# A mixture-of-experts block on one core: expert 0's first tile filled from ten token tiles, turned before the last ranks, with the next weights asked for at that tile's end

**Profiler page.** The page is one execution under the profiler, slowest core; times in us unless marked ns, Lnnn a source line. Parts: engine busy times, 40 slices in busy tenths (PEclk is TensorE's granted clock), DMA queues, the critical chain, the costliest instruction groups (busy, mean ns, idle before and its releaser), DMA issues.

```text
span 532.7 us, 10825 instructions
## 1 busy us (share of the span) xinstructions
PE 480.4 (90%) x3439; PEld 445.2 (84%) x3440; DVE 325.6 (61%) x816; ACT 264.9 (50%) x586; POOL 203.6 (38%) x207
## 2 busy tenths in 40 slices
PE   1988989999998299999999999999999999999970
PEld 0555777787787199999999999999999999999960
DVE  4695776786876366466467467468458458444440
ACT  2445576566565264364465465455355355443430
POOL 6396544558776651124124024024033033033032
PEclk9999999999999679999999999999999999999995
DMA  8930000009011439226226225225325320120111
GB/s 275 341 122 1 1 0 2 2 21 355 22 41 62 175 118 348 74 45 201 76 46 186 93 47 172 102 45 174 104 45 171 108 45 10 34 45 12 29 23 15
DMA packets 18977, 50.45 MB, mean 95 GB/s; under 512 B 3520, under 2 KB 11584, under 8 KB 15616
## 3 DMA queue, kind: packets, MB, share of 16 engines
q1 hardware_dynamic: 8288, 19.87, 11.0%
q10 hardware_dynamic: 3168, 19.82, 10.8%
q0 software_dynamic: 7488, 10.35, 9.9%
HBM read 33.94 MB, written 16.62 MB: 95 GB/s over the span
## 4 chain that ended last, share of the span: by engine, by line
PE 72%; DVE 8%; issue 7%; POOL 6%; DMA 2%; ACT 2%; DVEq 0%; POOLq 0%; SPq 0%; ACTq 0%
PE ps L1068 39%; PE ps L1078 19%; PE ps L957 3%; PE ps L921 3%; PE ps L1091 2%; PE ps L1056 2%; PE ps L873 2%; POOL xs L486 1%; DVE mx L1255 1%; POOL p_sb L472 1%; DVE s_sb L1240 1%; PE ps L892 1%; POOL x_all L518 1%; DMA x_all<-in_x 1%; PE ps L832 1%
## 5 line engine op out<-in xcount | busy, mean ns | idle before, releaser
L1068 PE MATMUL ps<-xt,w_hi 128*128 128x288 f32 x1024 | 199.4, 299 | 1.3 <-issue 0.7
L571 POOL DMA_INDIRECT out<-y,idx x48 | 74.9, 1560 | 240.3 <-DVE y L1472 232.3
L1068 PEld LDWEIGHTS ps<-xt,w_hi 128*128 128x128 f32 x1024 | 156.6, 190 | 1.8 <-issue 1.8
L1078 PE MATMUL ps<-ht,w_hi 128*128 128x288 f32 x512 | 120.2, 295 | 0.8 <-DVE ht L1458 0.8
L1068 PE MATMUL ps<-xt,w_lo 128*128 128x288 f32 x512 | 110.2, 297 | 0.0
L1453 DVE TENSOR_TENSOR hid<-sg,ps 128x288 f32<-128x288 f32 x128 | 57.9, 452 | 71.0 <-ACT sg L745 70.8
L745 ACT ACTIVATE sg<-ps 128x288 f32<-128x288 f32 x128 | 52.8, 412 | 94.4 <-PE ps L1068 94.3
L1078 PEld LDWEIGHTS ps<-ht,w_hi 128*128 128x128 f32 x512 | 88.4, 188 | 1.0 <-DVE ht L1458 1.0
L1068 PEld LDWEIGHTS ps<-xt,w_lo 128*128 128x128 f32 x512 | 82.8, 190 | 0.0
L1458 DVE TENSOR_TENSOR ht<-hid,ht 128x288 fp32r<-128x288 f32 x128 | 58.3, 456 | 39.0 <-ACT ht L749 36.9
L749 ACT CAST ht<-hid 128x288 fp32r<-128x288 f32 x128 | 55.5, 434 | 42.0 <-DVE hid L1453 42.0
(11 more groups left out here) (154 smaller groups left out, 601.5 us busy)
## 6 DMA issues: line engine op xcount, KB each, us to landing
w_raw<-in_wg_t ACTq DMA_DIRECT2D x6, 1024.0 KB, 4.9
w_raw<-in_wu_t ACTq DMA_DIRECT2D x6, 1024.0 KB, 4.8
w_raw<-in_wd_t ACTq DMA_DIRECT2D x6, 1024.0 KB, 5.1
xs_t<-xs SPq DMA_DIRECT2D x17, 297.0 KB, 2.9
xs<-pad_rows SPq DMA_DIRECT2D x12, 297.0 KB, 9.4
x_all<-in_x SPq DMA_DIRECT2D x4, 512.0 KB, 7.2
w_raw<-in_wg_t SPq DMA_DIRECT2D x2, 1024.0 KB, 6.1
w_raw<-in_wu_t SPq DMA_DIRECT2D x2, 1024.0 KB, 9.1
```

Of the source, the lines that this page charges most:

```text
L571: pool.indirect_dma_start(out_rows, bass.IndirectOffsetOnAxis(ap=idx[0:TC, c:c + 1], axis=0), y[0:TC, c, :], None, bounds_check=NTOK - 1, ...
L1068: mm = pe.matmul(ps[2 * (i % 2) + m][:, 0:TR], lhsT=w[:, m, k * FI + i * P:k * FI + (i + 1) * P], rhs=xt[:, part, k, :], start=(k == 0 and ...
L1078: mm = pe.matmul(ps[4 + c][:, 0:TR], lhsT=w[:, 2, j * D + c * P:j * D + (c + 1) * P], rhs=ht[:, part, j, :], start=(j == 0 and part == 0 a ...
```

**Old kernel.**

- median of 3 runs: 534.05 us (532.93 to 534.76)
- the profiled execution: 534.25 us, span 532.7 us
- TensorE busy: 480.4 us, 90% of the span
- VectorE, ScalarE, GpSimd busy: 325.6, 264.9, 203.6 us
- granted clock, mean: 0.975
- granted clock in 170 to 175, 175 to 180, 180 to 190 us: 1.00, 0.81, 0.50
- granted clock in 190 to 195, 195 to 200 us: 0.82, 1.00
- chain that ended last: PE 72%, DVE 8%, issue 7%, POOL 6%

**Task.**

```python
x = x + tanh(g_xattn[0]) * attention(layernorm(x), ctx, ctx, mask)
xf = layernorm(x).reshape(-1, 256)                     # 2048 tokens
logits = xf @ gate_w.T                                 # (2048, 8)
top_v, top_i = top_k(logits, 2); probs = softmax(top_v)
combine = einsum('tk,tke->et', probs, one_hot(top_i, 8))
for e in range(8):                                     # scan over the experts
    hidden = silu(xf @ wg[e].T) * (xf @ wu[e].T)
    out += combine[e][:, None] * (hidden @ wd[e].T)
x = x + tanh(g_ffn[0]) * out.reshape(x.shape)
```

**Modification.** Expert 0's first tile is filled from token tiles 0 to 9 alone. TensorE counts expert 0's rows among those ten tiles (column E_COL); VectorE makes `short`, what is missing of 288, and adds it to the row numbers of all later rows of expert 0 (in tiles 10 and 11 through `rank`, in 12 to 15 through `region0`) and to its count, so that later rows begin behind the first tile and the gap keeps its padding. The load of tile 0 now waits for the scatters of those ten tiles, and stands ahead of the second output store. The scatters of tile 9 are issued ahead of the scale of tile 14. TensorE turns tile 0 ahead of the last ranks, which go to another bank; ScalarE takes the upper half ahead of the last exponentials, VectorE the lower half ahead of the last ranks and placing. The tables and the meta data of tile 0 are made inside tile 0, behind its first step. The weights of expert 2 are asked for behind the last step of tile 0 instead of behind steps 3, 5 and 7.

```diff
@@ -205,7 +206,6 @@
         pool_go = sem("pool_go")
         dve_go = sem("dve_go")
-        sp_go = sem("sp_go")
         pool_c = sem("pool_c")
         dve_c = sem("dve_c")
         act_c = sem("act_c")
...
@@ -340,26 +341,22 @@
                 for i in range(1, MIN_TILES):
                     sp.dma_start(tile_of(e * REGION + i * TR), pads).then_inc(early_pads, 16)
+            def load_rows(row, t):
+                if not isinstance(t, int) or t > 0:
+                    sp.wait_ge(xs_free, t + 1)
+                sp.dma_start(xs_t[0:TC, :, :], tile_of(row)).then_inc(in_xs, 16)
             for b in range(B):
+                if b == B - 1:
+                    sp.wait_ge(rows_sent[0], SENT[0])
+                    load_rows(0, 0)
                 sp.wait_ge(x2_done, (b + 1) * TPB)
                 sp.dma_start(out_v[:, b, :, :], x_all[:, b * TPB:(b + 1) * TPB, :]).then_inc(out_init, 16)
                 if b == 0:
                     sp.wait_ge(split_lo, 6)
                     load_weights(1)
-            def load_rows(row, t):
-                if not isinstance(t, int) or t > 0:
-                    sp.wait_ge(xs_free, t + 1)
-                sp.dma_start(xs_t[0:TC, :, :], tile_of(row)).then_inc(in_xs, 16)
-            for n in range(2):
-                sp.wait_ge(rows_sent[n], SENT[n])
             sp.wait_ge(rows_there, 1)
-            sp.wait_ge(rows_there, sp.value_load(need_i[0:1, 0:1], min_val=1, max_val=2))
-            sp.sem_inc(sp_go, 1)
-            load_rows(0, 0)
-            sp.wait_ge(rows_there, 2)
             sp.wait_ge(tab_done, 1)
             load_rows(TR, 1)
@@ -485,7 +482,7 @@
                 for k in range(2):
                     pool.indirect_dma_start(xs, bass.IndirectOffsetOnAxis(ap=slot[:, k, t:t + 1], axis=0),
                                             xrow[:, k, t, :], None)\
-                        .then_inc(rows_sent[max(0, t // GT - (NG - 3))], 16)
+                        .then_inc(rows_sent[0 if t < FIRST_TILES else 1], 16)
             def scale(t, u):
@@ -551,8 +548,8 @@
             send(GT + 3)
             scale(NT - 3, 1)
             send(2 * GT)
+            send(2 * GT + 1)
             scale(NT - 2, 0)
-            send(2 * GT + 1)
             scale(NT - 1, 1)
             for t in range(2 * GT + 2, NT):
                 send(t)
@@ -733,12 +730,15 @@
                     normalise2(t, t % 2)
                 route_t(t, t % 2)
                 copy_rows(t, t % 2)
-            chances(NG - 1)
             def upper_x(t, k):
                 act.wait_ge(xt_ps, 2 * t + (k + 1))
                 act.copy(xt[:, 0, k, :], ps[6 + k][:, 0:TR]).then_inc(xt_hi, 1)
+            for k in range(KC):
+                upper_x(0, k)
+            chances(NG - 1)
             def silu(t, i):
                 act.wait_ge(gu_ps, IC * t + (i + 1))
@@ -791,8 +791,12 @@
                         y_back(t)
                     if i == 4 and not first:
                         weigh(t, before)
-                    if load and i in (3, 5, 7):
+                    if load and not first and i in (3, 5, 7):
                         next_weight(split[0], (i - 3) // 2)
+                if load and first:
+                    act.wait_ge(xt_ps, 2 * KC)
+                    for k in range(3):
+                        next_weight(split[0], k)
             def expert_rest(e):
                 n = act.value_load(n_i[0:1, bass.ds(e, 1)], min_val=MIN_TILES, max_val=EXPERT_TILES)
...
@@ -898,18 +900,22 @@
                     pe.wait_ge(ot_done, 2 * t)
                 transpose2(ps[7][:, D:2 * D], o_n[:, u, :]).then_inc(ot_ps, 1)
-            def ranks(j):
+            def ranks(j, bank, early=False):
                 pe.wait_ge(sel_done, j + 1)
                 if not isinstance(j, int) or j > 0:
                     pe.wait_ge(slot_done, j)
                 flat = sel[:, :, :].rearrange("p t e -> p (t e)")
-                pe.matmul(ps[2][:, R_COL:R_COL + GT * NE], lhsT=tri[:, :], rhs=flat, start=True, stop=True)
+                if early:
+                    for n in range(FIRST_TILES % GT + 1):
+                        pe.matmul(bank[:, E_COL:E_COL + NE], lhsT=ones_b[:, :], rhs=sel[:, n - 1, :] if n else cum[:, :],
+                                  start=(n == 0), stop=(n == FIRST_TILES % GT))
+                pe.matmul(bank[:, R_COL:R_COL + GT * NE], lhsT=tri[:, :], rhs=flat, start=True, stop=True)
                 for n in range(1, GT):
-                    pe.matmul(ps[2][:, R_COL + n * NE:R_COL + GT * NE], lhsT=ones_b[:, :],
+                    pe.matmul(bank[:, R_COL + n * NE:R_COL + GT * NE], lhsT=ones_b[:, :],
                               rhs=flat[:, 0:(GT - n) * NE], start=False, stop=True, skip_group_check=True)
-                pe.matmul(ps[2][:, R_COL:R_COL + GT * NE].rearrange("p (t e) -> p t e", t=GT), lhsT=ones_b[:, :],
+                pe.matmul(bank[:, R_COL:R_COL + GT * NE].rearrange("p (t e) -> p t e", t=GT), lhsT=ones_b[:, :],
                           rhs=cum[:, :].unsqueeze(1).to_broadcast([P, GT, NE]),
                           start=False, stop=True, skip_group_check=True).then_inc(rank_ps, 1)
@@ -958,6 +964,19 @@
                                        rhs=vb_flat[:, bass.ds(v0, HC * VW)], start=(j == 0), stop=(j == HCH - 1))
                 mm.then_inc(o_ps, 1)
+            def rows_t(t, first=False):
+                if first:
+                    pe.wait_ge(in_xs, 16 * (t + 1))
+                else:
+                    pe.wait_ge(in_xs, 16 * t + 2 * 16)
+                    pe.wait_ge(y2_done, 2 * t)
+                    pe.wait_ge(y2_act, t)
+                for k in range(KC):
+                    for c in range(CH):
+                        mm = pe.transpose(ps[6 + k][:, c * TC:(c + 1) * TC], xs_t[0:TC, c, k * P:(k + 1) * P],
+                                          ident[0:TC, 0:TC])
+                    mm.then_inc(xt_ps, 1)
             def attend(t, g, r, b_scores, b_values):
                 u = r % 2
                 if has(t, 2):
...
@@ -1026,7 +1045,7 @@
                 if t == NT - 2:
                     route_t(t - 2, t % 2)
                     pe.wait_ge(s_copied, NT)
-                    ranks(NG - 2)
+                    ranks(NG - 2, ps[2], True)
             pe.wait_ge(lg_copied, NG - 1)
             logits(NT - GT, 0, 0)
             out_t(NT - 1, 1)
@@ -1035,27 +1054,15 @@
             for t in range(NT - GT + 1, NT):
                 route_t(t, t % 2)
                 logits(t, t % 2, t % GT)
-            ranks(NG - 1)
+            rows_t(0, True)
+            ranks(NG - 1, ps[4])
             for n in range(GT + 1):
-                mm = pe.matmul(ps[0][:, 0:NE], lhsT=ones_b[:, :], rhs=cum[:, :] if n == GT else sel[:, n, :],
+                mm = pe.matmul(ps[5][:, 0:NE], lhsT=ones_b[:, :], rhs=cum[:, :] if n == GT else sel[:, n, :],
                                start=(n == 0), stop=(n == GT))
             mm.then_inc(rank_ps, 1)
-            def rows_t(t, first=False):
...
@@ -1096,7 +1103,9 @@
                     gate_up(t, u, i)
                     if i == 0 and not first:
                         down(t, u_before, IC - 1, True)
-                    if i == 2 and not first:
+                    if i == 2 and first:
+                        pe.wait_ge(counts_read, 1)
+                    elif i == 2:
                         pe.wait_ge(yt_act, t)
                         pe.wait_ge(yt_dve, t)
                     if i >= 2:
@@ -1121,9 +1130,7 @@
                 with pe.Fori(1, n) as i:
                     expert_tile(t + i, u, u)
-            rows_t(0, True)
             pe.wait_ge(split_lo, 6)
-            pe.wait_ge(xt_lo, 1)
             expert_tile(0, 0, 1, True)
             pe.wait_ge(tab_done, 1)
             expert_rest(0, 0)
...
@@ -1391,7 +1398,16 @@
             choose(NG - 2)
             out_n(NT - 2, 0)
             residual(NT - 3, 1)
-            read_ranks(NG - 2)
+            read_ranks(NG - 2, ps[2])
+            step(dve.tensor_scalar(short[:, :], ps[2][:, E_COL:E_COL + 1], -1.0, float(TR), ALU.mult, ALU.add))
+            settle()
+            step(dve.tensor_scalar(short[:, :], short[:, :], 0.0, None, ALU.max))
+            dve.wait_ge(rank_read, NG - 1)
+            settle()
+            step(dve.tensor_scalar(rank[:, FIRST_TILES % GT:GT, 0:1], rank[:, FIRST_TILES % GT:GT, 0:1], short[:, 0:1], None,
+                                   ALU.add))
+            step(dve.tensor_scalar(region0[:, 0:1], region0[:, 0:1], short[:, 0:1], None, ALU.add))
+            settle()
             place_rows(NG - 2)
             out_n(NT - 1, 1)
             residual(NT - 2, 0)
@@ -1400,20 +1416,6 @@
             residual(NT - 1, 1)
             take_logits(NG - 1)
             choose(NG - 1)
-            read_ranks(NG - 1)
-            dve.wait_ge(rank_read, NG)
-            step(dve.tensor_scalar(need[:, :], rank[:, 0, 0:1], float(TR), -1.0, ALU.is_ge, ALU.mult))
-            settle()
```

(78 more changed lines are left out.)

**After the run.** New time over old: 0.9944, so faster.

The changed kernel takes 530.38 us (median of 17 runs, 529.18 to 533.91) against 534.05 us before: a ratio of 0.9944, 95% interval 0.9929 to 0.9958. It is faster, by about 3 us by the ratio of all runs and 3.7 by the medians. The profiled execution has a span of 528.9 us against 532.7.

What follows compares the result with a forecast made beforehand. TensorE was taken to set the expert phase's time, so the end moves with tile 0's start: 5.6 - 1.2 - 0.3 = 4.1 us gained, giving 529.9 us, range 527.0 to 532.8.

Steps and rivals of the forecast that it cites:

- a start 5.6 us earlier: TensorE, start of the expert phase: products from about 182.3 us instead of 187.9, as tile 0's load goes after tile 9.
- 1.2 us of waiting for tile 1's rows: TensorE, end of tile 0: rows there at about 200.6 us, wanted at 199.4, a new wait of 1.2 us.
- 0.3 us for the tables: VectorE's tables, now inside tile 0 and some 3 us long, may cost 0.3 us.
- The four scatters without a break: Tile 9's scatters, sent without the break seen behind the first at 167.8 us, end near 173.4 us.
- The landing: Scatters of tile 0's rows: 2.45 us to land, then 2.94 to load, putting the rows in place near 179 us.
- not 0.7: Scales of tiles 14 and 15, now behind tile 9's scatters, move logits and sel by 0.7 us, to 181.5.
- where I allowed 0.8: After sel at 181.5 us come rank matmuls and the lower half of xt; products from about 182.3.
- The placing: place_rows of the last group comes about 1.3 us later; the last scatter ends near 195.0 instead of 193.7 us.
- 17.1 us behind its start as before: TensorE would turn tile 1's rows 17.1 us after its start, unchanged from before, at 199.4 us.
- not needed in time: Expert 2's weights, asked for later, are not needed in time; the sum gives this no term.
- The slower side: VectorE, overloaded in tile 0, falls behind every product; tile 1's rows come 7 us late, about 536; slower 0.04.

**Why the prediction came out right, and where its steps missed.**

The prediction said 529.9 us within 527.0 to 532.8, and 530.38 was measured. Its account was a start 5.6 us earlier, less 1.2 us of waiting for tile 1's rows and 0.3 us for the tables.

The traces of different runs are shifted against each other ahead of all changed work, by 0.62 us between before and after. So times below are compared from a GpSimd scale near 120 us on (121.52 us before, 120.90 after); "on before's scale" means with these 0.62 us added to a time of the kernel after.

**The main cause.** TensorE's first product comes 5.6 us earlier (6.18 in the raw traces), because tile 0's rows no longer wait for token tile 11 and are turned while VectorE chooses; the wait of 4.8 us for them is gone. 3.2 us of that reaches the end. It gets there only because expert 2's weights are asked for later: with the requests put back to where they were, and all else as changed, the kernel took 535.06 us, no faster than before (534.05). The later requests alone, in the kernel before, gave 532.91 us (ratio 0.9977, interval 0.9958 to 0.9996), less than the two together (0.9944). So neither part alone carries the whole gain. With tile 0 filled from one token tile more it took 533.41 us. The other reorderings in the change were not each undone by a run.

**The start: right in size, by errors that cancel.** The four scatters without a break ended at 173.2 us on before's scale, where I said 173.4 (the break before lay behind the second of them, between 169.13 and 172.53 us, and not behind the first). The landing was read too long. The chain shows 2.45 us for the last scatter before, but that includes the 0.96 us of the instruction itself; from its end it is 1.5 us. I added 2.45 to the end of a scatter. Tile 0's rows were in place at 177.4 us (178.0 on before's scale), not near 179, which moved nothing, as TensorE was still at the logits. The first product hung on sel (VectorE's last choice of experts), and sel came 1.1 us later than before, not 0.7. The rest is the clock: the last logits run at a granted clock of 0.50 (1.2 GHz), 1.02 us where they took 0.61. The scale of tile 14 behind the scatters leaves TensorE idle for 1.2 us near 173 us, ahead of that fall. With that scale first again, sel came 0.7 us earlier in the trace and the kernel measured no faster (531.07 us); but its last logits took 1.02 us too, so what lowered the clock ahead of them is not shown. Against the late sel stood the step behind it: the first product started 0.35 us after the end of sel, where I allowed 0.8. That the two errors are of one size is luck.

**The wait for tile 1's rows: named rightly, 1.2 predicted, 0.7 measured, by errors that cancel.** On before's scale, the last scatter was to end at 195.0 us and ended at 196.4. The placing was 1.2 us later, about as I said; the other 1.5 us are scatters that took longer. Before, all eight scatters of the last group took 0.96 us each; after, the last three took 1.26, 1.56 and 1.56. The timeline of the kernel after shows them beside VectorE's splits of expert 1's weights, which now run in the same stretch:

```profile
189.56 0.96 POOL L483 DMA_INDIRECT xs<-big,slot  x1 [0.30 <-issue]
189.66 1.22 DVE L1496 TENSOR_TENSOR w_lo<-w_raw,w_hi 128x1024 fp32r<-128x1024 f32 x1
...
190.83 1.26 POOL L483 DMA_INDIRECT xs<-big,slot  x1 [0.30 <-issue]
191.53 1.22 DVE L1496 TENSOR_TENSOR w_lo<-w_raw,w_hi 128x1024 fp32r<-128x1024 f32 x1
192.39 1.56 POOL L483 DMA_INDIRECT xs<-big,slot  x1 [0.30 <-issue]
193.40 1.21 DVE L1496 TENSOR_TENSOR w_lo<-w_raw,w_hi 128x1024 fp32r<-128x1024 f32 x1
194.26 1.56 POOL L483 DMA_INDIRECT xs<-big,slot  x1 [0.30 <-issue]
```

Each long scatter began while a split ran, and ended 1.2 us after the end of that split. Against this stood the landing, 1.5 instead of 2.45 us, so that the rows came at 200.9 us where 200.6 was predicted (the terms given for it, 195.0 + 2.45 + 2.94, make 200.4; the 0.2 beyond has no source). TensorE wanted them at 200.3, not 199.4, for the reason that follows; that shortened the wait.

**What tile 0 itself cost: the clock was left out, and the tables cost nothing.** "17.1 us behind its start as before" failed. From the first product to where TensorE wanted tile 1's rows it took 17.9 us, and with the wait of 0.7 us 18.65 instead of 17.12. The loss is in the first products: the first second-stage product (the one with the down weights) starts 7.37 us after the first product, where before it was 6.61 us:

```profile
189.07 0.29 PE L1085 MATMUL ps<-ht,w_hi 128*128 128x288 f32 x1
```

and before:

```profile
194.49 0.30 PE L1078 MATMUL ps<-ht,w_hi 128*128 128x288 f32 x1
```

TensorE's products begin at the lower clock in both kernels. A group of four takes 1.17 us there and 0.69 at the full clock; the slow ones go on for 5.4 us after, and for 3.5 us before. That is 0.8 us not in the sum. From there to tile 1's rows the two kernels take 10.56 and 10.51 us, so the tables, priced at 0.3 us, cost TensorE less than 0.1 in the changed kernel.

**The late requests: "not needed in time", so priced at nothing. This step missed twice.** It is true that the weights were not needed. But the move was no bystander: with it undone the changed kernel is 4.7 us slower by the medians (4.0 by the ratios to before), because tile 1's rows lost their slack of 6.7 us to the earlier start and then share the DMA engines with 2 MB of weights. And it has a price of its own. The three requests take 0.34, 0.93 and 1.54 us on ScalarE's queue, its loads of loop counts follow, and tile 1's first silu on ScalarE waits until 208.85 us; TensorE, which needs what comes of it, idles for 1.5 us. Before, 0.7 us were lost at the loop's start, which is gone, so the net is 0.8 us. With the same requests on SyncE's queue the wait went, and tile 0's result was turned back 1.9 us earlier.

Together: 5.6 less 0.8 (clock), 0.7 (rows), 0.8 (ScalarE's queue) and 0.2 (turning tile 1 took 0.72 instead of 0.50 us) is 3.1 us, against 3.2 measured. The prediction's total of 4.1 is 0.9 too high: three terms of 1.8 us in all were missing, and against them the waiting was put 0.5 too high and the tables 0.3. So the number is nearer than its terms, and that part is luck. Where tile 1's rows are turned the kernel is still 4.0 us ahead of before; the rest is lost right behind it, in tile 1.

**The slower side.** It was to come if tile 1's rows were 7 us late through VectorE, at 536 us. A loss of that kind was measured, 535.06 us, with TensorE waiting 5.3 us for tile 1's rows; but through DMA engines shared with weights, not through VectorE.

**What now sets the end.** By the traces, the start no longer does alone. With tile 0 started 0.7 us earlier (the scale of tile 14 first) the end came 1.4 us later; started 2.6 us later (tile 0 turned behind the last ranks), it came 0.9 us later. Both times it moved the way that tile 1's rows were turned (1.4 and 1.8 us later). These are single executions, and the timing separates neither kernel from the changed one (ratios 0.9946 and 0.9945 against 0.9944), so this is read, not shown. That VectorE's splits hold up the scatters is read from six traces and was not isolated by a run of its own.

**What to carry to other kernels.**

When a stage is started earlier, list every transfer that used to have slack behind it, with its number (here 6.7 us), and ask what else is on the DMA engines in the new window; the move of an unrelated request may decide whether the gain arrives. Ask at which clock the moved stage will begin: the same products took 0.8 us longer here. An issue on a queue that also computes is not free when it comes in a burst (2.8 us for three requests here). And read whether a row of the chain includes the issuing instruction before its time is added to an end.

**What the runs showed of the hardware.**

- Indirect scatters by GpSimd take 0.96 us each, and 1.25 to 2.45 us where VectorE's subtractions of 128x1024 with both inputs in SBUF run back to back; their starts then keep VectorE's rhythm of 1.87 us (192.39 and 194.26, beside 191.53 and 193.40). In six traces, all 19 scatters of this length began while such a subtraction ran, or at most 0.04 us before it, and each ended 1.2 us after that subtraction's end (191.53 + 1.22 is 192.75, and the scatter of 192.39 ended at 193.95). Three scatters began 0.09 to 0.10 us ahead of a subtraction and took 0.96 us. The Trainium skill, SBUF — State Buffer, section "Who interferes with whom", says that a VectorE instruction with two SBUF inputs contends with a GpSimd instruction that reads SBUF; the trace agrees, with a scatter of 1.56 us that began inside a subtraction (192.39) and one of 0.96 us that began 0.10 us ahead of one (189.56). The same section infers that such an instruction does not stall the making of descriptors; here the scatters, whose row numbers lie in SBUF, are longer by up to 1.5 us, and the measurement decides that they are held, though not which of their parts is.
- Transfers in the same window stretch each other: with weights under way, at a DMA share of 0.87, a 297 KB load took 5.47 us, and 2.94 at a share of 0.37; a scatter to its landing took 5.12 us at 0.87, and 3.06 at 0.24.
- A wait of 5.3 us on TensorE was followed by the lower clock: the granted clock was 0.50 in 205 to 210 us and twelve products took 2.94 us instead of 1.6.
- Three requests for 1 MB each, one after the other, took 0.34, 0.93 and 1.54 us on ScalarE's queue with the DMA engines at a share of 0.91 (204 to 207 us). In the kernel before with the late requests, at a share of 0.52, they took 0.33, 0.45 and 0.44 us; but with eleven token tiles they took 0.34, 0.46 and 0.49 at a share of 0.93. So the burst alone does not make them long, and the share does not either; the cause is open.
